# One mLSTM and RWKV layer on one core: v ahead of skip, the state product next to the scores, the k transposes behind them, the g rows on ScalarE's DMA queue

## The chip, the cores and the metric

The kernel runs on one core of a Trainium2 chip. The metric is the device time of one execution in microseconds (us). A core has the engines TensorE (PE in the rows, its weight loads PEld), VectorE (DVE), ScalarE (ACT), GpSimd (POOL) and SyncE (SP), each with a program of its own that it works off in order; they wait for each other by semaphores. A name with a q behind it (SPq) is the engine's queue of issued instructions.

## The reference

The input x has 16 sequences of 512 tokens and 256 features. Two blocks read the same normalised x, and both results are added to x. Shortened, with the layer norms' gains and the biases left out:

```python
xn = layernorm(x)
# block 1: mLSTM, 8 heads of 64
x_t, r_t = layernorm(xn) @ W_up_l.T, layernorm(xn) @ W_up_r.T
x_c = silu(causal_conv_feat(x_t))                 # 4 taps along the features
q, k, x_skip = x_c @ W_q.T, x_c @ W_k.T / 8, x_c @ W_skip.T
v, o = x_t @ W_v.T, sigmoid(x_t @ W_o.T)
i, f = 15 * tanh((x_c @ W_i.T) / 15), 15 * tanh((x_c @ W_f.T) / 15)
# scan over tokens, per head:
m_new = max(f + m, i); ie = exp(i - m_new); fe = exp(f - m_new + m)
c = fe * c + ie * outer(v, k); n = fe * n + ie * k
h = (c @ q) / max(n . q, 1)
out1 = ((layernorm_per_head(o * h) + x_skip) * silu(r_t)) @ W_down.T + xn
# block 2: RWKV channel mix
xr, xk = mix(xn, previous token's xn, mu_r), mix(xn, previous token's xn, mu_k)
out2 = sigmoid(xr @ W_r.T) * (square(relu(xk @ W_k.T)) @ W_v.T)
result = x + out1 + out2
```

## The kernel before

The scan is computed in chunks of 128 tokens (a tile). Within a chunk the outputs are a masked, decayed product of q and k (the scores) times v, plus q times a carried state; after the chunk the state is decayed and updated. A body `b` is one sequence of 512 tokens: two halves `h` of 256 tokens, and in each half two tiles `c`. 15 bodies run in a loop and the last one is written out. In each half the engines work on the two tiles of half h and, behind tile 1, on the front of half h + 1 (its normalised x, conv, gates, q, k and the channel mix).

**TensorE** (`body`, L951 to L969). For a tile it does the r product (in tile 1 the o product before it), the skip product, the scores (L845), the transposes of k (`k_tokens`, L854), in tile 1 the transposes of the next x (L745), the v product, then `numerators`: q times the state (L867) and scores times v (L874), both into one PSUM bank pair, and the state update (L884, not in the last tile of a sequence). The scores and the state product contract over 64 rows, two heads side by side in the array (64*128 in the rows); the other products use all 128 rows. Products with an F32R high and low half take three matmuls. `half_end` then does the conv (with a wait for x_low), the channel mix's k, the transposes of tile 0's result, the channel mix's r, o, the down projection of tile 0 (L751 on wd), gates, q, k, and so on.

**PSUM ring.** Four banks are handed out in a fixed order that `ring_order` writes down. A product takes the next bank and waits until the user four places before it has been emptied; the engine that empties a bank raises `ring_emptied`. The bank of the tile 0 down projection is the one that the channel mix's k held, which ScalarE empties with its Relu (L1048).

**VectorE** (`body`, L1530 to L1587). For tile 0: add r's bias (L1429), q_dec (q times the decays g, L1451 and L1452, with a wait for g's DMA), add skip's bias (L1440), weigh the scores (L1471), copy v with its bias (L1478), SiLU of r (L1434), weight k (L1461), gate_skip (L1444); then, when the numerators are there, the denominators (L1486), the decay of the state (L1490), the gated hidden values hid (L1496), the state update (L1505) and head statistics (L1511). For tile 1 the next x is normalised (L1296) after r; after k and v come x_low (L1305, the low half of the next x), mix (L1313, in half 0 alone, or L1311, and L1327), then the denominators, the decay (in half 0 alone), hid, mix_low twice (L1338), gate_skip, the statistics and the conv's SiLU (L1352), which ScalarE needs (L1023) ahead of the Relu at L1048.

**GpSimd** (`body`, L1244 to L1261). It masks the decays, multiplies sr by the gain (L1195, behind gate_skip), and then normalises the heads of the tile behind the statistics: small steps L1212 to L1225, then four steps over 128x512 (L1231, L1232, L1235, L1236). After tile 0's it forms the base of the next output (L1171, L1173).

**ScalarE and SyncE.** In the front, VectorE's gate rows give the arguments of two exponentials on ScalarE (`front_exps`, L1078 and L1079), which stand between the copies of q0 and q1. SyncE (`spread_rows`, L680) writes the row M to DRAM, reads it back to all partitions into `dec[0]` and `dec[1]` (four transfers), then writes the row g to DRAM, waits, and reads it back into `g_all` (two transfers): all on one DMA queue.

Of the kernel before, what the change touches and what calls it, by code (L numbers as in the profile page):

```python
# [24 lines left out]
def ring_order(kind):  # L25
# [8 lines left out]
    out = []  # L34
    for h in range(2):
        front = kind == "body" or h == 0
        out += [(p, h, 0) for p in ("r", "skip", "kt", "v")]
        out += [(p, h, 1) for p in ("o", "r", "skip", "kt")]
        out += [(p, h + 1, 0) for p in ("xf", "xa")] if front else []
        out += [("v", h, 1)]  # L40
# [31 lines left out]
def mlstm_rwkv_block(nc, x, ln_g, ln_b, mh_g, mh_b, W_up_l, b_up_l, W_up_r, b_up_r, W_down, b_down,  # L72
# [25 lines left out]
    with keep:  # L98
# [575 lines left out]
        def _(sp):  # L674
# [5 lines left out]
            def spread_rows(first, n):  # L680
# [13 lines left out]
                sp.wait_ge(exp_rows_ready, 2 * n + 2)  # L694
                if not first:
                    sp.wait_ge(g_spread, 32 * n)
                sp.dma_start(rows_dram[1], row_g[:]).then_inc(g_saved, 16)
                sp.wait_ge(g_saved, 16 * (n + 1))
                if not first:
                    sp.wait_ge(q_dec_ready, 2 * n)  # L700
                for j in range(2):
                    p = slice(HD * j, HD * (j + 1))
                    sp.dma_start(g_all[p], rows_dram[1][j:H:2, :].partition_broadcast(HD)).then_inc(g_spread, 16)
# [22 lines left out]
        def _(pe):  # L726
# [130 lines left out]
            def numerators(kind, b, h, c):  # L857
# [6 lines left out]
                for j in range(PAIRS):  # L864
                    for i in range(2):
                        p = slice(HD * i, HD * (i + 1))
                        pe.matmul(num_ps[:, i, j * HW:(j + 1) * HW], q_dec[p, j, :], state[p, j, :],  # L867
                                  start=j == 0, stop=False, skip_group_check=True)
                emptied(kind, b, ("v", h, c))
# [81 lines left out]
            def body(b, last):  # L951
                kind = "last" if last else "body"
                for h in range(2):
                    n = b * 2 + h
                    front = not (last and h == 1)
                    for c in range(2):
                        if c == 1:
                            tokens(kind, b, h, c, "o", xa_t[h], wo, KD)
                        tokens(kind, b, h, c, "r", xa_t[h], wr, KD)
                        tokens(kind, b, h, c, "skip", xc, ws, KP)  # L960
                        scores(b, h, c)
                        k_tokens(kind, b, h, c)
                        if c == 1 and front:
                            transposes_x(kind, b, h + 1, n + 1)
                        tokens(kind, b, h, c, "v", xa_t[h], wv, KD)
# [13 lines left out]
        def _(act):  # L979
# [92 lines left out]
            def front_exps(kind, b, r, n):  # L1072
# [6 lines left out]
                nc.scalar.activation(row_g[:], row_i[:], ACT.Exp).then_inc(exp_rows_ready, 1)  # L1079

# [9 lines left out]
            def front_rest(kind, b, r, n):  # L1090
# [3 lines left out]
                front_heads(kind, b, r, "q", 0)  # L1094
                front_exps(kind, b, r, n)
                front_heads(kind, b, r, "q", 1)
# [173 lines left out]
        def _(dve):  # L1270
# [259 lines left out]
            def body(b, last):  # L1530
                kind = "last" if last else "body"
                reset_state(b)
                for h in range(2):
# [7 lines left out]
                    for c in range(2):  # L1541
                        if c == 1:
                            add_bias(kind, b, h, 1, "o")
                        add_bias(kind, b, h, c, "r")
                        if c == 1 and front:
# [3 lines left out]
                        if c == 0:  # L1549
                            weigh_scores(b, h, 0)  # L1550
                            v_copy(kind, b, h, 0)
# [3 lines left out]
                        else:  # L1555
# [3 lines left out]
                            v_copy(kind, b, h, 1)  # L1559
# [81 lines left out]
```

## Time and profile before

| | us |
|---|---|
| median of 3 runs | 1681.54 |
| lowest and highest of them | 1680.63, 1681.85 |
| the profiled execution | 1682.08 |
| its span (first to last instruction) | 1680.3 |
| TensorE busy in it | 1636.9 |
| VectorE busy | 1264.2 |
| GpSimd busy | 1030.5 |
| ScalarE busy | 754.0 |

The granted TensorE clock was 0.993 of full speed over the span. One half takes some 50 us, one body some 100. In a row of the timeline the first number is the start, the second the time to the end of the last of the xN instructions in it; a matmul's own time includes its way through the array, so the cost of a group in a dense stream is read from one group's start to the next one's. The worked half is half 1 of a body in the middle of the span, from 835.98 on; half 0 of the same body is the one before it.

### The profile page before, as it was taken

The page shows a single profiled execution, that of the slowest core. Times are in us where ns is not written, and L with a number is a line of the kernel's source. Part 1 is how long each engine was busy: PE and PEld are TensorE (multiplying, and loading weights), DVE is VectorE, ACT ScalarE, POOL GpSimd, SP SyncE. Part 2 cuts the span into 40 slices and gives each one's busy share as a digit, 9 for nine tenths or more (in the row PEclk, how much of TensorE's full clock was granted, in tenths as well). Part 3 has the DMA queues.
Part 4 walks back from the last instruction along what each step waited for, and adds up shares of the span by engine and source line. Part 5 has one row for each costly group of instructions (what it writes and reads, how often), then busy time and mean ns, then how long its engine had stood idle before and what let it go on. Part 6 is the DMA issues. An engine that isn't in the chain of part 4 may idle for free.

```text
span 1680.3 us, 37020 instructions
## 1 busy us (share of the span) xinstructions
PE 1636.9 (97%) x12792; PEld 1458.7 (87%) x12792; DVE 1264.2 (75%) x2833; ACT 754.0 (45%) x1793; POOL 1030.5 (61%) x1506
## 2 busy tenths in 40 slices
PE   7899999999999999999999999999999999999996
PEld 5788888988889888888988889898888998888995
DVE  4587777787777787777787777788777778777774
ACT  3444345444445444444544444534444544434541
POOL 6175656675656666556666565666565667565665
PEclk9999999999999999999999999999999999999998
DMA  7101111101111101111101111101111110111110
GB/s 235 33 23 48 44 51 50 35 25 47 44 50 50 38 22 50 47 44 50 50 14 45 47 44 50 51 26 34 47 44 50 50 35 25 47 44 51 51 31 22
DMA packets 112396, 77.61 MB, mean 46 GB/s; under 512 B 7904, under 2 KB 108640, under 8 KB 112368
## 3 DMA queue, kind: packets, MB, share of 16 engines
q1 hardware_dynamic: 109904, 77.26, 16.0%
q10 hardware_dynamic: 2464, 0.01, 0.1%
q8 instruction: 14, 0.23, 0.1%
q14 instruction: 14, 0.11, 0.0%
HBM read 68.33 MB, written 8.91 MB: 46 GB/s over the span
## 4 chain that ended last, share of the span: by engine, by line
PE 81%; DVE 9%; issue 4%; DMA 1%; ACT 1%; POOL 1%; SPq 0%; POOLq 0%; ACTq 0%; DVEq 0%
PE ring L751 13%; PE ring L753 11%; PE ring L752 11%; PE ring L829 9%; PE ring L831 8%; PE ring L830 8%; PE num_ps L874 5%; PE sc_ps L845 4%; PE num_ps L867 3%; PE ring L854 2%; DVE mixed_lo L1338 2%; PE ring L745 2%; PE sc_ps L884 2%; DVE mixed L1327 2%; PE ring L895 1%
## 5 line engine op out<-in xcount | busy, mean ns | idle before, releaser
L1120 ACT ACTIVATE k_w<-sr 128x512 f32<-128x512 f32 x64 | 40.2, 629 | 325.7 <-DVE sr L1429 325.7
L1195 POOL TENSOR_TENSOR sr<-sr,mhg_all 128x512 f32<-128x512 f32 x64 | 82.1, 1283 | 147.7 <-DVE sk L1444 147.7
L1189 POOL TENSOR_SCALAR_AFFINE_SELECT dec<-dec 128x1024 f32<-128x1024 f32 x64 | 70.5, 1102 | 153.2 <-ACT dec L1112 153.1
L1112 ACT ACTIVATE dec<-dec,cols_aw 128x128 f32<-128x128 f32 x512 | 153.2, 395 | 0.0
L751 PE MATMUL ring<-xc_hi,wk_hi 128*128 128x256 f32 x512 | 148.0, 289 | 0.0
L753 PE MATMUL ring<-xc_hi,wq_lo 128*128 128x256 f32 x512 | 144.9, 283 | 0.0
L752 PE MATMUL ring<-xc_lo,wk_hi 128*128 128x256 f32 x512 | 144.8, 283 | 0.0
L751 PE MATMUL ring<-xc_hi,wq_hi 128*128 128x256 f32 x512 | 144.8, 283 | 0.0
L752 PE MATMUL ring<-xc_lo,wq_hi 128*128 128x256 f32 x512 | 144.8, 283 | 0.0
L753 PE MATMUL ring<-xc_hi,wk_lo 128*128 128x256 f32 x512 | 144.7, 283 | 0.0
L1181 POOL TENSOR_TENSOR base<-base,xa 128x512 f32<-128x512 f32 x32 | 41.5, 1297 | 152.1 <-DVE xa L1409 152.1
L874 PE MATMUL num_ps<-v_sb,dec 128*128 128x65 f32 x1024 | 127.9, 278 | 0.8 <-DVE v_sb L1478 0.7
L874 PEld LDWEIGHTS num_ps<-v_sb,dec 128*128 128x128 f32 x1024 | 119.1, 191 | 5.5 <-issue 1.2
L1225 POOL TENSOR_TENSOR mh_sc<-mh_sc,minus_half 128x8 f32<-128x8 f32 x64 | 105.5, 1648 | 5.0
L751 PEld LDWEIGHTS ring<-xc_hi,wk_hi 128*128 128x128 f32 x512 | 97.7, 191 | 5.3 <-ACT q_t L1086 5.0
L829 PE MATMUL ring<-ws_hi,xc_hi 128*128 128x512 f32 x256 | 100.3, 392 | 0.0
L831 PE MATMUL ring<-ws_hi,xc_lo 128*128 128x512 f32 x256 | 99.8, 390 | 0.0
L830 PE MATMUL ring<-ws_lo,xc_hi 128*128 128x512 f32 x256 | 99.5, 389 | 0.0
L752 PEld LDWEIGHTS ring<-xc_lo,wk_hi 128*128 128x128 f32 x512 | 97.8, 191 | 0.0
L753 PEld LDWEIGHTS ring<-xc_hi,wk_lo 128*128 128x128 f32 x512 | 97.8, 191 | 0.0
L753 PEld LDWEIGHTS ring<-xc_hi,wq_lo 128*128 128x128 f32 x512 | 97.6, 191 | 0.0
L751 PEld LDWEIGHTS ring<-xc_hi,wq_hi 128*128 128x128 f32 x512 | 97.5, 190 | 0.0
(246 smaller groups left out, 5654.1 us busy)
## 6 DMA issues: line engine op xcount, KB each, us to landing
dec<-row_scratch SPq DMA_DIRECT2D x128, 256.0 KB, 4.1
g_all<-row_scratch SPq DMA_DIRECT2D x64, 256.0 KB, 3.9
xin<-in_L_attn_x_dram SPq DMA_DIRECT2D x32, 256.0 KB, 2.7
out_dram<-base SPq DMA_DIRECT2D x64, 128.0 KB, 1.9
stage<-in_L_attn_W_q_dram SPq DMA_DIRECT2D x1, 1024.0 KB, 7.3
stage<-in_L_attn_W_k_dram SPq DMA_DIRECT2D x1, 1024.0 KB, 9.9
stage<-in_L_attn_W_v_dram SPq DMA_DIRECT2D x1, 1024.0 KB, 6.7
stage<-in_L_attn_W_o_dram SPq DMA_DIRECT2D x1, 1024.0 KB, 8.9
```

Of the source, the lines that this page charges most:

```text
L751: pe.matmul(dst, w[0], act[0], start=first, stop=False, skip_group_check=True)
L752: pe.matmul(dst, w[0], act[1], start=False, stop=False, skip_group_check=True)
L753: return pe.matmul(dst, w[1], act[0], start=False, stop=last, skip_group_check=True)
L829: pe.matmul(bank, lhs[0], w[0][:, k, :], start=k == 0, stop=False)
L830: pe.matmul(bank, lhs[0], w[1][:, k, :], start=False, stop=False)
L831: mm = pe.matmul(bank, lhs[1], w[0][:, k, :], start=False, stop=k == nk - 1)
L845: mm = pe.matmul(sc_ps[:, j, i * T:(i + 1) * T], k_t[p, i, t], q_t[p, i, t], start=i == 0, stop=True, skip_group_check=True)
L874: mm = pe.matmul(num_ps[:, i, j * HW:(j + 1) * HW], dec[c][:, i, j, :], v_sb[:, hd * HW:(hd + 1) * HW], start=False, stop=True, skip_group ...
L1112: ins = nc.scalar.activation(dec[c][:, j, i, :], dec[c][:, j, i, :], ACT.Exp, scale=-1.0, bias=cols_aw[:, c, hd:hd + 1])
L1189: nc.gpsimd.affine_select(out=d, in_=d, compare_op=ALU.is_ge, fill=0.0, base=0, pattern=[[0, H], [1, T]], channel_multiplier=-1).then_inc( ...
L1195: nc.gpsimd.tensor_tensor(sr[c][:], sr[c][:], mhg_all[:], ALU.mult).then_inc(gain_ready, 1)
L1225: link(nc.gpsimd.tensor_tensor(rstd, q, minus_half[:], ALU.pow))
```

## The change

On TensorE, v goes directly behind r, ahead of skip. The state product (L867) becomes a function of its own, `from_state`, and goes directly behind the scores; the k transposes follow it, directly ahead of the product of scores and v. In tile 1 the transposes of the next x go ahead of the scores. The ring's order follows this. On VectorE the v copy goes behind r's bias, ahead of the next x's normalisation. On ScalarE the copies of q1 go ahead of the two exponentials, and ScalarE itself then issues the DMA that writes the row g. SyncE reads g back between the two halves of `dec`.

```diff
@@ -34,10 +34,10 @@
     out = []
     for h in range(2):
         front = kind == "body" or h == 0
-        out += [(p, h, 0) for p in ("r", "skip", "kt", "v")]
-        out += [(p, h, 1) for p in ("o", "r", "skip", "kt")]
+        out += [(p, h, 0) for p in ("r", "v", "skip", "kt")]
+        out += [(p, h, 1) for p in ("o", "r", "v", "skip")]
         out += [(p, h + 1, 0) for p in ("xf", "xa")] if front else []
-        out += [("v", h, 1)]
+        out += [("kt", h, 1)]
         ahead = iter(FRONT)
         for end in HALF_END:
             if end:
@@ -691,16 +691,14 @@
                     for j in range(2):
                         rows = rows_dram[0][j:H:2, c * T:(c + 1) * T]
                         sp.dma_start(dec[c][:, j], rows.partition_broadcast(T)).then_inc(m_spread[c], 16)
-                sp.wait_ge(exp_rows_ready, 2 * n + 2)
-                if not first:
-                    sp.wait_ge(g_spread, 32 * n)
-                sp.dma_start(rows_dram[1], row_g[:]).then_inc(g_saved, 16)
-                sp.wait_ge(g_saved, 16 * (n + 1))
-                if not first:
-                    sp.wait_ge(q_dec_ready, 2 * n)
-                for j in range(2):
-                    p = slice(HD * j, HD * (j + 1))
-                    sp.dma_start(g_all[p], rows_dram[1][j:H:2, :].partition_broadcast(HD)).then_inc(g_spread, 16)
+                    if c == 0:
+                        sp.wait_ge(g_saved, 16 * (n + 1))
+                        if not first:
+                            sp.wait_ge(q_dec_ready, 2 * n)
+                        for j in range(2):
+                            p = slice(HD * j, HD * (j + 1))
+                            sp.dma_start(g_all[p], rows_dram[1][j:H:2, :].partition_broadcast(HD)
+                                         ).then_inc(g_spread, 16)
 
             def body(b, last):
                 for h in range(2):
@@ -854,7 +852,7 @@
                     mm = pe.transpose(bank[:, j * T:(j + 1) * T], k_t[:, j, c * T:(c + 1) * T], ident[:])
                 mm.then_inc(filled, 1)
 
-            def numerators(kind, b, h, c):
+            def from_state(b, h, c):
 
                 t = tile_of(b, h, c)
                 if h == 0 and c == 0:
@@ -866,6 +864,9 @@
                         p = slice(HD * i, HD * (i + 1))
                         pe.matmul(num_ps[:, i, j * HW:(j + 1) * HW], q_dec[p, j, :], state[p, j, :],
                                   start=j == 0, stop=False, skip_group_check=True)
+
+            def numerators(kind, b, h, c):
+
                 emptied(kind, b, ("v", h, c))
                 for i in range(2):
                     pe.wait_ge(sc_emptied[i], sc_free(b, h, c, 1, i))
@@ -957,12 +958,13 @@
                         if c == 1:
                             tokens(kind, b, h, c, "o", xa_t[h], wo, KD)
                         tokens(kind, b, h, c, "r", xa_t[h], wr, KD)
+                        tokens(kind, b, h, c, "v", xa_t[h], wv, KD)
                         tokens(kind, b, h, c, "skip", xc, ws, KP)
-                        scores(b, h, c)
-                        k_tokens(kind, b, h, c)
                         if c == 1 and front:
                             transposes_x(kind, b, h + 1, n + 1)
-                        tokens(kind, b, h, c, "v", xa_t[h], wv, KD)
+                        scores(b, h, c)
+                        from_state(b, h, c)
+                        k_tokens(kind, b, h, c)
                         numerators(kind, b, h, c)
                         if not (h == 1 and c == 1):
                             state_update(kind, b, h, c)
@@ -1077,6 +1079,10 @@
                     act.wait_ge(cols_ready, n)
                 nc.scalar.activation(rows_aw[32:32 + H, :], row_f[:], ACT.Exp).then_inc(exp_rows_ready, 1)
                 nc.scalar.activation(row_g[:], row_i[:], ACT.Exp).then_inc(exp_rows_ready, 1)
+                act.wait_ge(exp_rows_ready, 2 * n + 2)
+                if kind != "first":
+                    act.wait_ge(g_spread, 32 * n)
+                act.dma_start(rows_dram[1], row_g[:]).then_inc(g_saved, 16)
 
             def front_heads(kind, b, r, use, j):
 
@@ -1092,8 +1098,8 @@
                 front_gates_low(kind, b, r, n)
                 front_gates(kind, b, r)
                 front_heads(kind, b, r, "q", 0)
+                front_heads(kind, b, r, "q", 1)
                 front_exps(kind, b, r, n)
-                front_heads(kind, b, r, "q", 1)
                 front_heads(kind, b, r, "k", 0)
 
             def gt_copy(kind, b, h, c):
@@ -1542,13 +1548,13 @@
                         if c == 1:
                             add_bias(kind, b, h, 1, "o")
                         add_bias(kind, b, h, c, "r")
+                        v_copy(kind, b, h, c)
                         if c == 1 and front:
                             x_normalise(kind, n + 1)
                         q_decayed(kind, b, h, c)
                         skip(kind, b, h, c)
                         if c == 0:
                             weigh_scores(b, h, 0)
-                            v_copy(kind, b, h, 0)
                             silu_r(b, h, 0)
                             k_weighted(kind, b, h, 0)
                             gate_skip(b, h, 0)
@@ -1556,7 +1562,6 @@
                             silu_r(b, h, 1)
                             weigh_scores(b, h, 1)
                             k_weighted(kind, b, h, 1)
-                            v_copy(kind, b, h, 1)
                             if front:
                                 x_low(kind, b, h + 1, n + 1, h2)
                                 mix(kind, b, h + 1, n + 1, h2)
```

## Rows read from the trace of the kernel before

**Rows 1.** The page's first part: busy us, share of the span, instructions.
```profile
PE 1636.9 (97%) x12792; PEld 1458.7 (87%) x12792; DVE 1264.2 (75%) x2833; ACT 754.0 (45%) x1793; POOL 1030.5 (61%) x1506
```

**Rows 2.** The waits: waiter, releaser, us in total, times, longest.
```profile
PE ring L751 <- ACT kact L1048: 12.3, 15, 0.9
...
ACT rows_aw L1078 <- DVE row_i L1400: 159.4, 32, 5.1
...
DVE carry L1451 <- DMA g_all<-row_scratch: 71.6, 32, 3.2
```

**Rows 3.** TensorE's timeline, half 1, tile 0: start, us, instruction.
```profile
835.98 0.40 PE L829 MATMUL ring<-wr_hi,xa_t_hi 128*128 128x512 f32 x1
...
837.39 0.40 PE L829 MATMUL ring<-ws_hi,xc_hi 128*128 128x512 f32 x1
...
840.23 1.16 PE L845 MATMUL sc_ps<-q_t,k_t 64*128 64x128 f32 x16
841.32 0.66 PE L854 MATMUL ring<-ident,k_t 128*128 128x128 f32 x4
841.73 0.48 PE L829 MATMUL ring<-wv_hi,xa_t_hi 128*128 128x512 f32 x1
...
843.30 1.11 PE L867 MATMUL num_ps<-state,q_dec 64*128 64x65 f32 x16
844.34 2.00 PE L874 MATMUL num_ps<-v_sb,dec 128*128 128x65 f32 x16
846.27 0.69 PE L884 MATMUL sc_ps<-v_sb,k_w 128*64 128x65 f32 x16
```

**Rows 4.** TensorE's timeline, half 1: tile 1's scores, and tile 0's down projection.
```profile
852.60 1.16 PE L845 MATMUL sc_ps<-q_t,k_t 64*128 64x128 f32 x16
...
867.94 0.36 PE L751 MATMUL ring<-wd_hi,gt_hi 128*128 128x256 f32 x1 [0.78 <-ACT kact L1048]
```

**Rows 5.** The chain that ended last, half 1, tile 1: start, us, what.
```profile
854.35 0.87 PE ring L745 x8
```

**Rows 6.** VectorE's timeline, half 1, tile 0.
```profile
841.80 1.28 DVE L1471 TENSOR_TENSOR dec<-sc_ps,dec 128x512 f32<-128x512 f32 x2
843.40 0.69 DVE L1478 TENSOR_TENSOR v_sb<-ring,bv_all 128x512 f32<-128x512 f32 x1 [0.32 <-PE ring L831]
...
844.83 0.69 DVE L1461 TENSOR_TENSOR k_w<-ring,cols_aw 128x512 f32<-128x512 f32 x1
845.43 0.68 DVE L1444 TENSOR_TENSOR sk<-sk,sr 128x512 f32<-128x512 f32 x1
...
846.46 1.31 DVE L1490 TENSOR_TENSOR state<-state,carry 128x260 f32<-128x260 f32 x1
```

**Rows 7.** GpSimd's timeline, half 1: the gain step and the base additions.
```profile
846.20 1.28 POOL L1195 TENSOR_TENSOR sr<-sr,mhg_all 128x512 f32<-128x512 f32 x1 [2.65 <-DVE sk L1444]
...
859.92 1.30 POOL L1171 TENSOR_TENSOR base<-xin,xf 128x512 f32<-128x512 f32 x1
861.30 1.62 POOL L1173 TENSOR_TENSOR base<-base,bd_all 128x512 f32<-128x512 f32 x1
```

**Rows 8.** VectorE's timeline, half 1, tile 1.
```profile
857.25 0.68 DVE L1305 TENSOR_TENSOR xa_t_lo<-ring,xa_t_hi 128x512 fp32r<-128x512 f32 x1
...
859.78 0.74 DVE L1496 SCALAR_TENSOR_TENSOR hid<-th_o,num_ps 128x256 f32<-128x256 f32 x2
860.44 1.33 DVE L1338 TENSOR_TENSOR mixed_lo<-mixed,mixed_hi 128x512 fp32r<-128x512 f32 x1
...
863.38 0.68 DVE L1444 TENSOR_TENSOR sk<-sk,sr 128x512 f32<-128x512 f32 x1
```

**Rows 9.** VectorE's and GpSimd's timelines, half 0 of the same body, tile 1.
```profile
807.68 0.77 DVE L1313 TENSOR_TENSOR mixed<-one_mu,xf_last 128x4 f32<-128x4 f32 x1
808.50 1.27 POOL L1236 TENSOR_TENSOR hid<-hid,sk 128x512 f32<-128x512 f32 x1
...
811.10 1.36 POOL L1173 TENSOR_TENSOR base<-base,bd_all 128x512 f32<-128x512 f32 x1
```

## The prediction

> **What bounds the kernel now.** I read the page first, then the waits, then the timelines of one half engine by engine. TensorE is busy 97% of the span [rows 1], and its matmul order is one fixed list, so its own time is the floor. In the waits its largest steady entry is one place: the c = 0 down projection waits for ScalarE's Relu (L1048), 12.3 us in 15 places, 0.8 us each, once per body [rows 2]. That wait is the end of a chain: v copy, x_low, mix, mix_low, gate_skip, statistics and SiLU on VectorE, then ScalarE, then TensorE at 867.94 [rows 4]. So there are two limits a few tenths apart: TensorE's own list, and VectorE's chain behind tile 1's scores. A change gains only if it shortens both.
>
> VectorE's chain is longer than its work. mix_low at 860.44 takes 1.33 us and ends at 861.76, 0.55 after POOL's first base addition has ended (859.92 + 1.30 = 861.22) [rows 7, 8]; its partner ends 0.55 after POOL's second one. In tile 0 the state decay starts at 846.46, takes 1.31 and ends 0.29 after POOL's gain step (846.20 + 1.28 = 847.48) [rows 6, 7]. The step that was issued later stands still until the other engine's step is over.
>
> The Trainium skill states this as a rule ("SBUF — State Buffer", section "Who interferes with whom": whichever of the two engines' steps starts first holds the shared port pair for its whole instruction). The trace agrees, with 0.55 and 0.29 us behind POOL's ends. It speaks against counting on TensorE's saving, since any shift changes who is first.
>
> **The change part by part, on TensorE.** No matmul is added or removed. In tile 0 from r to the end of the numerators it takes 846.27 - 835.98 = 10.29 us [rows 3]. In the new order: r 1.41 (837.39 - 835.98); v behind r, 1.40 like r, against 1.57 now (843.30 - 841.73), since it no longer stands between 64-row products; skip 2.84 as now; scores 1.09 now, 1.00 without the change to full rows behind it (16 products whose steps are 0.11 a pair, and 0.1 for the first pair, an estimate from 1.16 for the whole group); state product 1.04 now, 0.99 entered from a 64-row product; k transposes 0.41 now, 0.49 in front of the numerators; numerators 1.93 now, 1.88 entered from a full-row product. Sum 10.01: 0.28 saved. The transposes can cost 0.41 to 0.66 (their gap and their row), the two joins between 0 and 0.1 each, so the bounds are 0.1 and 0.4. I take 0.28. Tile 1 saves the same; the next x's eight transposes (0.87 [rows 5]) only change place. 64 tiles x 0.28 = 18 us if nothing else were late.
>
> The Trainium skill has a rule for the first part ("TensorEngine Tiling (Array Packing)", Key Properties: a change of tiling mode drains the engine). By that rule alone the sum would be those 18 us; the rows that follow make most of it a wait.
>
> **VectorE and the next x.** What the chain starts from comes later. Tile 1's scores start 5.72 behind the o product now (852.60 [rows 4] against 846.27 + 0.61, the state update's 0.69 [rows 3] less the last product's way through the array, an estimate); v (1.40) and the x transposes (0.87) now go first, so they start 7.99 behind it. The o product starts 0.28 earlier, at 846.60, so scores are at 854.59 instead of 852.60. The k transposes end behind 1.00 + 0.99 + 0.41 more, and are seen some 0.3 later, at 857.28; then k_weighted takes 0.60 (845.43 - 844.83 [rows 6]), and x_low begins at 857.88 against 857.25 [rows 8]: 0.63 later, with TensorE 0.5 earlier. All that v's earlier copy saves VectorE is spent waiting. x transposes earlier help nothing: x_low stands behind k_weighted in VectorE's program.
>
> **POOL, by issue order.** In tile 0 weighing starts with the end of the scores; these now start at 835.98 + 1.41 + 1.40 + 2.84 = 841.63, their last product 0.90 later, and VectorE sees it some 0.3 after that, at 842.83. Weighing to k_weighted is 844.83 - 841.80 = 3.03 now, less the v copy (0.69) and its wait (0.32 [rows 6]): 2.02. So k_weighted is at 844.85 and gate_skip at 845.45, 0.02 later than now, and the gain step on POOL with it, at 846.22. The state decay follows the numerators: 846.46 - 0.28 = 846.18. Now POOL is first by 0.26; afterwards VectorE is, by 0.04. If so the decay takes 0.3 to 0.4 (an estimate: 1.31 less the wait), hid and the statistics are 1.2 earlier, and POOL's norm with them. Of that I let POOL lose 0.35, an estimate, to the next-x normalisation and q_dec, which move behind the v copy and into its norm's small steps, so its base additions start 0.85 earlier and end at 861.80 (861.30 + the 1.36 that this step takes unhindered [rows 9] = 862.66, less 0.85).
>
> Then in half 1 mix_low is asked for at 860.44 + 0.63 = 861.07, ends at 861.80 + 0.55 = 862.35, and its partner starts 0.08 before that and takes 0.60: gate_skip at 862.87 against 863.38 [rows 8], 0.5 earlier. TensorE's list is also 0.5 shorter, so its 0.8 wait stays. In half 0 two more steps are caught: L1313, asked for at 808.31, finds POOL's last norm step (808.50 - 0.85 = 807.65, to 808.92) and ends there, against 807.68 + 0.77 = 808.45 now [rows 9]; and the decay waits for the second base addition (811.10 + 1.36 - 0.85 = 811.61), ends at 811.90, then hid (0.74 [rows 8]) and mix_low, at 812.56 + 0.68 = 813.24 against 812.46 + 0.55 = 813.01: 0.2 later. A body gains 0.5 - 0.2 = 0.3; 15.5 bodies give 4.7 us, and the last half, with no front behind it, 0.3. About 5 us.
>
> **What costs nothing, and its cover.** q1's copies ahead of the exponentials, and the new DMA issue behind them on ScalarE: ScalarE stands still 5.0 us per half there (159.4 in 32 [rows 2]). Behind the new issue are k0's copies and the gt copy, which q1's copies no longer stand before; without that cover the price is one issue, an estimate of under 0.5 us. g's rows skip dec's traffic on SP's queue; VectorE's wait for them (71.6 us in 32, 2.2 each [rows 2]) goes, and what is late next is v and then skip, from TensorE, so nothing is gained. SP now holds dec's second half behind g; its exponentials come later by that much, and tile 1's weighing, 15 us on, covers it. The state product waits for q_dec, which is over a microsecond ahead in both tiles. The state update waits for k_weighted, which ends 0.4 ahead in tile 0; if that cover is gone, each 0.1 is 3 us in all. TensorE's four banks turn as before from the conv on.
>
> **Rivals.** (B) POOL stays first in tile 0, by those 0.04 us: the decay ends at the gain step's end as now, POOL's norm and base additions keep their times, both mix_lows end as now, and all of TensorE's saving becomes a longer wait at L751: about 1682. For it: the margin is as small as the rounding of the rows. (C), slower: POOL first in tile 0, but its norm a few tenths earlier because the next-x steps have moved out of its way. It decides at 0.2: then the last norm step (808.50) starts before L1313 (808.31), which waits to 809.5 instead of ending at 808.45, 1.0 later; mix, decay and mix_low follow, of which the earlier base additions give back 0.3. That is 0.75 a body in half 0 and 0.1 in half 1: 0.85 x 15.5 = 13 us, 1695. For it: nothing but POOL's own luck holds L1313 free now. (D) POOL's base additions end before mix_low is asked for (another 0.75 earlier): the chain is shorter than TensorE's list and the whole 18 us come, 1664. Against it: POOL's rows leave little idle time in the norm. That the change doesn't do what it says I see only in the joins, bounded above.
>
> **How the numbers follow.** The profiled execution took 1682.08 (span 1680.3), 0.5 over the median of the runs shown, 1681.54. The forecast is 1682.1 - 5 = 1677. Chances: forecast 0.40 (its own range 1670 to 1680), B 0.20, C 0.23, D 0.12, a late state update or other loss 0.05. A measurement can tell about 0.2%, 3.4 us. Faster: D and most of the forecast, 0.46. Same: B and the rest of it, 0.27. Slower: 0.27. The range 1665 to 1695 reaches from D to C.
>
> **What would show it.** In the profile after: v at 1.40 and no LDWEIGHTS gap ahead of the state product (the step on TensorE); the c = 0 decay starting ahead of POOL's gain and taking under 0.5 (the order); x_low 0.6 later within its half and the L1048 wait as long or longer (the chain). Wrong would be: a decay still of 1.3 us (B or C), L1313 of over 1 us (C), no wait at L751 (D), or a wait of the state update for k_weighted.

## The result: 29 us faster, where 5 were forecast

The changed kernel takes **1652.42 us** (median, 1650.76 to 1652.74) against 1681.37 for the kernel before beside it: ratio 0.9822, 95% interval 0.9809 to 0.9836. The profiled execution took 1652.64, its span 1650.9, at a granted clock of 0.993 in both kernels. The direction was right. The size was not: 1652 lies below the range of 1665 to 1695.

The page's first part, after (busy us, share of the span, instructions), to be read against [rows 1]: TensorE does the same 12792 products in 26.9 us less busy time.

```profile
PE 1610.0 (98%) x12792; PEld 1459.7 (88%) x12792; DVE 1215.9 (74%) x2833; ACT 762.8 (46%) x1793; POOL 1023.5 (62%) x1506
```

The waits, after (waiter, releaser, us in total, times, longest), against [rows 2]. TensorE's wait for ScalarE's Relu is gone, and so is VectorE's for g; ScalarE's wait ahead of the exponentials fell from 159.4 to 67.4; most of the rest is now a wait for q1's product (ACT q_t, 65.5). New are a wait of TensorE for mix_low, 0.5 us once per body, one of ScalarE of 0.4 ahead of k's copies, behind the DMA issue (13.5 in 31), and one of ScalarE for dec's second half, which nobody on the path waits for.

```profile
PE ring L749 <- DVE mixed_lo L1344: 7.6, 16, 0.5
...
ACT dec L1118 <- DMA dec<-row_scratch: 75.7, 32, 3.1
ACT rows_aw L1080 <- DVE row_i L1406: 67.4, 31, 2.2
```

TensorE's timeline of half 1 of the same body, after (start, us, instruction), against [rows 3, 4]. All times here are 14.40 us earlier than in those rows, counted from the half's first r.

```profile
821.58 0.39 PE L827 MATMUL ring<-wr_hi,xa_t_hi 128*128 128x512 f32 x1
...
822.98 0.40 PE L827 MATMUL ring<-wv_hi,xa_t_hi 128*128 128x512 f32 x1
...
824.38 0.39 PE L827 MATMUL ring<-ws_hi,xc_hi 128*128 128x512 f32 x1
...
827.19 1.16 PE L843 MATMUL sc_ps<-q_t,k_t 64*128 64x128 f32 x16
828.19 1.01 PE L865 MATMUL num_ps<-state,q_dec 64*128 64x65 f32 x16
829.12 0.66 PE L852 MATMUL ring<-ident,k_t 128*128 128x128 f32 x4
829.62 1.90 PE L875 MATMUL num_ps<-v_sb,dec 128*128 128x65 f32 x16
831.45 0.69 PE L885 MATMUL sc_ps<-v_sb,k_w 128*64 128x65 f32 x16
...
845.87 0.39 PE L749 MATMUL ring<-xa_t_hi,wc_hi 128*128 128x256 f32 x1
...
852.52 0.36 PE L749 MATMUL ring<-wd_hi,gt_hi 128*128 128x256 f32 x1
```

From r to the end of the numerators it is now 831.45 - 821.58 = 9.87 us, against 10.29. The down projection at 852.52 starts with no wait shown, 1.02 earlier in its half than the 867.94 of [rows 4]. In front of the convolution's second half (845.87) a short wait has come: its bank is the one that the mix still reads.

**Where the 29 us came from.** Taking the time from the first product of each group on TensorE to the first of the next, as a mean over 25 halves from the middle of the span (half 0 and half 1 apart, then added), a body took 100.10 before and takes 98.26 now. That is 1.84 us, and times 15.5 bodies 28.5. By group:

| per body (two halves) | us |
|---|---|
| the four tiles, 0.41 each: scores, state product, numerators 0.10 each, v 0.17, skip of tile 1 0.10; against it k transposes of tile 0 +0.08, x transposes +0.17 in tile 1 | -1.64 |
| the wait at the c = 0 down projection (its o group 2.36 to 1.64) | -0.72 |
| new waits from the convolution to the channel mix's k (3.13 to 3.57, 2.92 to 3.31, 1.44 to 1.53) | +0.92 |
| from hid's transposes of c = 1 to k's second product (0.53 to 0.36, twice) | -0.36 |

That is 1.80; k's second product, 0.02 shorter in each half, is the rest. The first line is the new order of the products, the next two are the chain on VectorE, the last is ScalarE's order. The experiments take them apart.

### The profile page after: what moved, and what is told of

Its sections match the earlier page's. It is cut to its first block, busy times and chain, and to the rows that moved or that the text cites. A ratio compares the mean times of both kernels' runs of the same rounds, so it can differ in the third digit from the quotient of the medians.

```text
span 1650.9 us, 37020 instructions
## 1 busy us (share of the span) xinstructions
PE 1610.0 (98%) x12792; PEld 1459.7 (88%) x12792; DVE 1215.9 (74%) x2833; ACT 762.8 (46%) x1793; POOL 1023.5 (62%) x1506
## 4 chain that ended last, share of the span: by engine, by line
PE 89%; DVE 5%; issue 1%; POOL 1%; ACT 0%; POOLq 0%; DVEq 0%; ACTq 0%
PE ring L749 15%; PE ring L750 13%; PE ring L751 13%; PE ring L827 9%; PE ring L828 9%; PE ring L829 9%; PE num_ps L875 5%; PE sc_ps L843 4%; PE num_ps L865 3%; PE ring L852 2%; PE ring L896 2%; PE ring L743 2%; DVE mixed L1333 2%; PE sc_ps L885 1%; PE ring L798 1%
## 5 line engine op out<-in xcount | busy, mean ns | idle before, releaser
L1118 ACT ACTIVATE dec<-dec,cols_aw 128x128 f32<-128x128 f32 x512 | 156.7, 392 | 78.2 <-DMA dec<-row_scratch 75.7
L1201 POOL TENSOR_TENSOR sr<-sr,mhg_all 128x512 f32<-128x512 f32 x64 | 88.5, 1383 | 156.6 <-DVE sk L1450 156.6
L751 PE MATMUL ring<-xc_hi,wq_lo 128*128 128x256 f32 x512 | 145.0, 283 | 0.0
L751 PE MATMUL ring<-xc_hi,wk_lo 128*128 128x256 f32 x512 | 144.7, 283 | 0.0
L875 PE MATMUL num_ps<-v_sb,dec 128*128 128x65 f32 x1024 | 121.5, 272 | 0.4 <-DVE dec L1477 0.4
L1231 POOL TENSOR_TENSOR mh_sc<-mh_sc,minus_half 128x8 f32<-128x8 f32 x64 | 109.9, 1717 | 5.0
L1477 DVE TENSOR_TENSOR dec<-sc_ps,dec 128x512 f32<-128x512 f32 x128 | 82.5, 686 | 30.7 <-PE sc_ps L843 30.7
L751 PEld LDWEIGHTS ring<-xc_hi,wk_lo 128*128 128x128 f32 x512 | 97.5, 190 | 0.0
L751 PEld LDWEIGHTS ring<-xc_hi,wq_lo 128*128 128x128 f32 x512 | 97.2, 190 | 0.0
```

Source lines behind the costliest of these rows:

```text
L751: return pe.matmul(dst, w[1], act[0], start=False, stop=last, skip_group_check=True)
L875: mm = pe.matmul(num_ps[:, i, j * HW:(j + 1) * HW], dec[c][:, i, j, :], v_sb[:, hd * HW:(hd + 1) * HW], start=False, stop=True, skip_group ...
L1118: ins = nc.scalar.activation(dec[c][:, j, i, :], dec[c][:, j, i, :], ACT.Exp, scale=-1.0, bias=cols_aw[:, c, hd:hd + 1])
L1201: nc.gpsimd.tensor_tensor(sr[c][:], sr[c][:], mhg_all[:], ALU.mult).then_inc(gain_ready, 1)
L1231: link(nc.gpsimd.tensor_tensor(rstd, q, minus_half[:], ALU.pow))
L1477: nc.vector.tensor_tensor(dec[c][:, j], sc_ps[:, j, :].rearrange("p (i t) -> p i t", i=PAIRS), dec[c][:, j], ALU.mult).then_inc(sc_emptied ...
```

## The experiments

### Orders alone, queues alone

**e1, the orders alone** (TensorE, VectorE and the turn of the banks as after; ScalarE and SP as before):

```diff
-                front_heads(kind, b, r, "q", 1)
                 front_exps(kind, b, r, n)
+                front_heads(kind, b, r, "q", 1)
...
-                act.dma_start(rows_dram[1], row_g[:]).then_inc(g_saved, 16)
+                sp.dma_start(rows_dram[1], row_g[:]).then_inc(g_saved, 16)
```

> The changed orders on TensorE and VectorE with the ring, without the change on ScalarE and SyncE (exponentials between q0 and q1, all row transfers on SyncE's queue, g last). Theory: the gain has two independent parts, the orders (a tile 0.41 us shorter on TensorE, the down projection's wait gone, a new wait of some 0.4 behind the conv) and the place of q1's copies (0.2 per half at the last k product). This kernel has the first alone: 1652 + 31 x 0.2 = 1658. Rival, the earlier g rows carry it: within 5 us of 1681. Second rival, the parts need each other: above 1665.

Measured: 1658.16 (1656.88 to 1659.3), ratio 0.9848 (0.9827 to 0.9869). The theory's number. Against after, only one group of TensorE differs, hid's transposes of c = 1: 0.53 in both halves as before, against 0.36.

**e2, the other half alone**: the kernel before with g on the second queue and q1's copies ahead, TensorE's order untouched.

```diff
                 front_heads(kind, b, r, "q", 0)
+                front_heads(kind, b, r, "q", 1)
                 front_exps(kind, b, r, n)
-                front_heads(kind, b, r, "q", 1)
...
-                sp.dma_start(rows_dram[1], row_g[:]).then_inc(g_saved, 16)
+                act.dma_start(rows_dram[1], row_g[:]).then_inc(g_saved, 16)
```

> The kernel before with the change on ScalarE and SyncE alone: q1's copies ahead of the exponentials, g written by ScalarE, read back between the halves of dec. Theory: 0.2 per half at the last k product, which takes the bank that q1's copy empties: 1681 - 6 = 1675, and VectorE's wait for g gone without further effect. Rival, as predicted blind (nothing gained): 1681. Rival, g's earlier landing carries more: below 1670.

Measured: 1670.68 (1670.4 to 1671.84), ratio 0.9924 (0.9904 to 0.9945): 10 us, not nothing as the prediction had it. Hid's transposes of c = 1 are at 0.36 here too. All groups together are 0.48 a body shorter, 7 us. Of the other 3, 2 lie ahead of the loop: its first r starts at 132.52 in this profile and at 134.49 in that of before. That start differs by 1.3 between the two profiles of the changed kernel too (133.66 and 132.37), so those 2 are not shown to be the edit's.

**e3, q1's copies alone**:

```diff
                 front_heads(kind, b, r, "q", 0)
-                front_exps(kind, b, r, n)
                 front_heads(kind, b, r, "q", 1)
+                front_exps(kind, b, r, n)
```

> The kernel before with nothing but q1's copies ahead of the exponentials; all transfers stay on SyncE's queue. Theory: all of the gain of the run before is the bank that q1's copy empties, so 1675, equal to it within 2 us. Rival, the second queue is what pays: 1681.

Measured: 1679.13 (1675.86 to 1687.96), ratio 0.9999 (0.9979 to 1.0019). No difference. In its profiled execution the gap at hid's transposes went (0.36), but the state product, which needs q_dec and so g, took over 1.045 us in 17 of 64 tiles, up to 1.47. Before it was 7 of 64, in e2 and after none, in e1 one, by 0.10 over its usual 0.94. This profile is of the fastest of the ten runs, so what the slower ones lost is not shown.

**e12, the queue alone**, q1's copies behind it, SyncE as in e2:

```diff
                 nc.scalar.activation(row_g[:], row_i[:], ACT.Exp).then_inc(exp_rows_ready, 1)
+                act.wait_ge(exp_rows_ready, 2 * n + 2)
...
+                act.dma_start(rows_dram[1], row_g[:]).then_inc(g_saved, 16)
...
                 front_heads(kind, b, r, "q", 1)
```

> The kernel before with g's rows written by ScalarE and read back between the halves of dec, q1's copies behind the exponentials as before. Theory: the state product no longer waits for g now and then (1.2 us in the profile before, more in others), but the wait of the last k product for q1's bank stays: 1675 to 1680, with less spread than the kernel before. Rival, the queue carries all of the 10 us of both: 1670.

Measured: 1696.98 (1696.78 to 1697.32), ratio 1.0091 (1.0074 to 1.0107): 16 us **slower**. TensorE's longest steady wait is a new one, and ScalarE's timeline shows what it stands behind:

```profile
PE ring L749 <- ACT q_t L1088: 15.3, 31, 0.6
```

```profile
836.41 0.33 ACTq L1081 DMA_DIRECT2D row_scratch<-row_i  x1
836.86 0.84 ACT L1088 ACTIVATE q_t<-ring,q_bias 128x256 f32<-128x256 f32 x2 [0.48 <-ACT row_i L1077]
```

The DMA's issue and the wait ahead of it put q1's copies 0.48 later, and hid's transposes of c = 1 go from 0.53 and 0.54 to 1.13 and 1.07. The same wait stood in the trace of before, on the weight loads, among rows that the prediction didn't read:

```profile
PEld ring L751 <- ACT q_t L1086: 5.0, 29, 0.2
```

So the two edits need each other. Neither is a gain alone (q1 -1, within its scatter, and the queue +16); together they are worth 10 on the old order, and 6 on the new one (1658.16 against 1652.42).

### TensorE's order

**e6, the two 64-row products apart again**, all else as after:

```diff
                         scores(b, h, c)
-                        from_state(b, h, c)
                         k_tokens(kind, b, h, c)
+                        from_state(b, h, c)
```

> The changed kernel with the k transposes between the scores and the state product, so that the two 64-row products are apart again; v stays behind r. Theory: each tile pays 0.2 for two more changes between 64 and 128 rows, 64 x 0.2 = 13 us, of which k_weighted and x_low, 0.9 earlier on their input, give back up to 0.2 per half, 6 us: 1658 to 1665. Rival, the tile's gain came from v's place: 1652 within 3.

Measured: 1675.77 (1674.95 to 1677.02), ratio 0.9977 (0.9967 to 0.9987): 24 us over after, where 6 to 13 were expected. TensorE's timeline of this kernel, one tile:

```profile
838.89 1.16 PE L843 MATMUL sc_ps<-q_t,k_t 64*128 64x128 f32 x16
839.98 0.66 PE L852 MATMUL ring<-ident,k_t 128*128 128x128 f32 x4
840.56 1.11 PE L865 MATMUL num_ps<-state,q_dec 64*128 64x65 f32 x16
841.60 2.00 PE L875 MATMUL num_ps<-v_sb,dec 128*128 128x65 f32 x16
843.53 0.69 PE L885 MATMUL sc_ps<-v_sb,k_w 128*64 128x65 f32 x16
```

Scores 1.09, transposes 0.58, state product 1.04, numerators 1.93: 0.08 to 0.11 more each than after's 1.00, 0.50, 0.93, 1.83. Means over all tiles give 0.39 a tile, times 64 is 25 us, and the groups behind the numerators are as in after. So the whole of the extra time lies in the four groups at the two joins between 64-row and full-row products that are put back, about 0.2 for each join.

**e7, v back behind the k transposes**, with scores and state product still side by side:

```diff
                         tokens(kind, b, h, c, "r", xa_t[h], wr, KD)
-                        tokens(kind, b, h, c, "v", xa_t[h], wv, KD)
...
                         k_tokens(kind, b, h, c)
+                        tokens(kind, b, h, c, "v", xa_t[h], wv, KD)
                         numerators(kind, b, h, c)
```

> The changed kernel with v behind the k transposes again, on TensorE, in the ring and on VectorE; the state product stays next to the scores. Theory: TensorE's 24 us come from the two 64-row products standing side by side alone, v's place costs or gives TensorE nothing, and x_low stands behind the v copy instead of behind k_weighted at about the same time: 1652 within 4. Rival, v ahead of skip is what frees VectorE's chain: 1660 or more.

Measured: 1717.21 (1715.6 to 1718.82), ratio 1.021 (1.0193 to 1.0227): 65 us over after. The waits and the timeline name the main cause:

```profile
PE num_ps L875 <- DVE v_sb L1484: 54.7, 64, 0.9
```

```profile
858.12 0.48 PE L827 MATMUL ring<-wv_hi,xa_t_hi 128*128 128x512 f32 x1
...
860.63 1.99 PE L875 MATMUL num_ps<-v_sb,dec 128*128 128x65 f32 x16 [0.86 <-DVE v_sb L1484]
```

The numerators read v from its copy. Before, the state product stood between v and the numerators and covered that copy (843.30 to 844.34 in [rows 3]). Beside the scores it covers nothing, and v has to go elsewhere: its move behind r is the condition of the adjacency.

Some 13 of the 65 us come by way of the clock. The granted clock was 0.984 in this run, against 0.993 in after. Eight times in the loop, each time some 2 us behind the 0.86 us wait of a tile 0, it stands for 3.4 us at the lower of its two levels (1.2 of 2.4 GHz). A stretch's us, busy us of PE, PEld, DVE, ACT and POOL, granted clock, DMA:

```profile
349.90:353.30 3.40, 3.40 (x22) 2.73 (x20) 3.40 (x13) 0.00 (x0) 1.67 (x3) 0.51 0.00 0
```

The products of o step by 0.42 us in it instead of 0.23, and such a half is 1.5 to 1.9 us longer than the others of its kind. In after, the loop has no such stretch.

### VectorE and GpSimd

**e4, the decay behind hid**, so that the near tie with POOL's gain step falls the other way:

```diff
-                if not (h == 1 and c == 1):
-                    nc.vector.tensor_tensor(state[:], state[:], carry[:].unsqueeze(2).to_broadcast([T, PAIRS, HW]),
-                                            ALU.mult).then_inc(state_decayed, 1)
...
                 ins.then_inc(num_emptied, 1)
+                if not (h == 1 and c == 1):
+                    nc.vector.tensor_tensor(state[:], state[:], carry[:].unsqueeze(2).to_broadcast([T, PAIRS, HW]),
+                                            ALU.mult).then_inc(state_decayed, 1)
```

> The changed kernel with the state decay behind the two hid steps on VectorE, so that in tile 0 it is issued some 0.6 us behind POOL's gain step instead of 0.1 ahead of it. Theory: the decay again ends 0.3 behind the gain step, statistics and POOL's norm come 0.9 later, the base additions hold mix_low, and TensorE waits 0.5 to 0.9 longer per half: 1667 to 1680. Rival, the order of these two steps doesn't matter: 1652 within 3.

Measured: 1653.46 (1653.11 to 1654.05), ratio 0.9824 (0.9803 to 0.9844), the same as after. VectorE's and POOL's timelines of this kernel show the decay held again, to 0.29 behind the gain's end (832.32 against 832.03):

```profile
831.31 1.01 DVE L1503 TENSOR_TENSOR state<-state,carry 128x260 f32<-128x260 f32 x1
```

```profile
830.74 1.29 POOL L1201 TENSOR_TENSOR sr<-sr,mhg_all 128x512 f32<-128x512 f32 x1 [2.07 <-DVE sk L1450]
```

Half 1 became 0.39 longer and half 0 0.28 shorter.

**e5, the kernel before with POOL's gain behind the norm's small steps**, asks the same from the other side:

```diff
-                    gain(b, h, 0)
                     scaled = norm_scale(b, h, 0)
+                    gain(b, h, 0)
                     norm(b, h, 0, *scaled)
```

> The kernel before with GpSimd's gain step of tile 0 behind the small norm steps, so that it no longer stands beside VectorE's state decay. Theory: the decay takes 0.4 instead of 1.3, statistics and norm are 0.9 earlier, the gain takes 1.3 of it back unless the norm has to wait anyway, and the down projection's wait of 0.7 per body shrinks by at most 0.3: 1674 to 1680. Rival, the decay's stand decides the chain: 1668.

Measured: 1682.61 (1681.42 to 1685.18), ratio 1.001 (1.0 to 1.0019). In the grouped lines the decay's mean falls from 1262 ns to 647, and the time does not move. But this kernel can't tell what the tie is worth: POOL's power step comes 1.6 earlier in its half, the gain step of 1.60 now stands behind it, and the base additions start where they did (23.95 us into half 1, before 23.94).

**e8, the base additions behind tile 1's norm**, out of mix_low's way (their waits for the stored output stay where they were):

```diff
                     if front:
-                        front_base(kind, n + 1, (h + 1) % 2)
+                        for j in range(2):
+                            pool.wait_ge(out_stored[j], 16 * (n + 1))
                     gain(b, h, 1)
                     norm(b, h, 1, *norm_scale(b, h, 1))
                     if front:
+                        front_base(kind, n + 1, (h + 1) % 2)
```

> The changed kernel with GpSimd's two base additions behind tile 1's norm, so that they no longer stand beside mix_low. Theory: what is left of the wait at the channel mix's k product (some 0.4 per half) is mix_low waiting for these additions; it goes, 31 x 0.4 = 12 us: 1640. Rival, the wait is VectorE's own work (x_low behind the k transposes): 1652 within 3.

Measured: 1667.67 (1666.38 to 1668.31), ratio 0.9926 (0.9901 to 0.995): 16 us over after, against the expected gain. The new waits behind the convolution did shrink (3.57 to 2.94, 3.31 to 3.21). But the additions now meet the gate rows. VectorE's timeline, then POOL's, then TensorE's waits, of this kernel:

```profile
870.01 1.33 DVE L1392 TENSOR_TENSOR rows_aw<-row_i,row_F 8x256 f32<-8x256 f32 x1
871.28 1.50 DVE L1393 TENSOR_TENSOR row_M<-row_m,row_F 8x256 f32<-8x256 f32 x1
872.81 0.41 DVE L1402 TENSOR_TENSOR row_f<-rows_aw,row_M 8x256 f32<-8x256 f32 x1
```

```profile
869.39 1.68 POOL L1173 TENSOR_TENSOR base<-xin,xf 128x512 f32<-128x512 f32 x1
871.15 1.35 POOL L1175 TENSOR_TENSOR base<-base,bd_all 128x512 f32<-128x512 f32 x1
```

```profile
PE ring L749 <- DVE gt_lo L1350: 23.1, 33, 1.8
```

Two steps of the kind that takes 0.41 at 872.81 take 1.33 and 1.50, and end 0.27 and 0.28 behind POOL's additions (871.07 and 872.50); the exponentials and the gt copy behind them are late, and TensorE waits for gt_lo in every half. The state update also waits for k_weighted now, 5.7 us in 15 places.

**e9, the next x's normalisation ahead of the v copy** on VectorE, all else as after:

```diff
                         add_bias(kind, b, h, c, "r")
-                        v_copy(kind, b, h, c)
                         if c == 1 and front:
                             x_normalise(kind, n + 1)
+                        v_copy(kind, b, h, c)
```

> The changed kernel with the next x's normalisation ahead of the v copy on VectorE, directly behind r's bias, where it stood before. New theory, after the decay's place proved to matter little: GpSimd's small norm steps of tile 0 run freely now because the normalisation and q_dec have moved behind them, and this is what brings the base additions forward. With it back, the small steps are held again by some 0.6, the base additions come later, mix_low with them, and TensorE waits 0.3 to 0.6 more per half: 1660 to 1671. Rival, the down projection's wait went for TensorE's reasons alone: 1652 within 3.

Measured: **1642.08** (1641.47 to 1642.38), ratio 0.9775 (0.9751 to 0.9798): 10 us faster than after, against the expectation, and the best version here. VectorE's and POOL's timelines of after, in half 1 ahead of the base additions:

```profile
837.17 0.41 DVE L1302 TENSOR_SCALAR xf<-xin,ln_mv,ln_sc 128x256 f32<-128x256 f32 x1
...
838.53 0.68 DVE L1458 TENSOR_TENSOR q_dec<-q_t,g_all 128x512 f32<-128x512 f32 x1
...
839.89 0.77 DVE L1440 SCALAR_TENSOR_TENSOR sr<-k_w,sr 128x512 f32<-128x512 f32 x1
```

```profile
836.80 1.80 POOL L1231 TENSOR_TENSOR mh_sc<-mh_sc,minus_half 128x8 f32<-128x8 f32 x1
838.68 1.44 POOL L1237 TENSOR_TENSOR hid<-hid,mh_sc 128x512 f32<-128x512 f32 x1
840.19 1.37 POOL L1238 TENSOR_TENSOR hid<-hid,mh_sc 128x512 f32<-128x512 f32 x1
```

and the same stretch with the normalisation ahead:

```profile
831.52 0.69 DVE L1458 TENSOR_TENSOR q_dec<-q_t,g_all 128x512 f32<-128x512 f32 x1
...
833.68 1.55 DVE L1440 SCALAR_TENSOR_TENSOR sr<-k_w,sr 128x512 f32<-128x512 f32 x1
...
840.25 1.28 DVE L1344 TENSOR_TENSOR mixed_lo<-mixed,mixed_hi 128x512 fp32r<-128x512 f32 x2
```

```profile
830.75 1.69 POOL L1231 TENSOR_TENSOR mh_sc<-mh_sc,minus_half 128x8 f32<-128x8 f32 x1
832.52 1.04 POOL L1237 TENSOR_TENSOR hid<-hid,mh_sc 128x512 f32<-128x512 f32 x1
833.64 1.04 POOL L1238 TENSOR_TENSOR hid<-hid,mh_sc 128x512 f32<-128x512 f32 x1
...
839.02 1.29 POOL L1179 TENSOR_TENSOR base<-base,bd_all 128x512 f32<-128x512 f32 x1
```

In after, q_dec starts 0.15 ahead of POOL's first large norm step, silu is under way when the second begins, and both norm steps stretch from 1.04 to 1.44 and 1.37. With the normalisation ahead, q_dec falls into POOL's power step and holds nothing, and silu is itself held (1.55), where it has time until the scores. The last base addition ends at 840.31 as mix_low is asked for at 840.25, and mix_low's mean falls from 748 ns to 680. On TensorE the groups from the convolution to the down projection lose 0.64 a body (3.57 to 3.23, 3.31 to 3.21, 1.53 to 1.42, 1.64 to 1.55), times 15.5 is 9.9 us: the whole gain.

**e10, on top of e9, without the k transposes of a sequence's last tile**, whose state nobody reads (their use of a bank and the k_weighted behind them go too; only TensorE's lines are shown):

```diff
-                        k_tokens(kind, b, h, c)
+                        if not (h == 1 and c == 1):
+                            k_tokens(kind, b, h, c)
```

> The kernel with the normalisation ahead of the v copy (1642), and without k's transposes and k_weighted in the last tile of each sequence, whose state is never used. Theory: TensorE no longer waits for VectorE there, so its list is the time, 16 x 0.5 = 8 us less: 1634. Rival, VectorE's chain is as long as TensorE's list: 1640 or more.

Measured: 1652.21 (1650.71 to 1652.79), ratio 0.9825 (0.9809 to 0.9841): 10 us slower than with them. One use of the four banks fewer makes 53 a body instead of 54, and the banks are counted from 0 in each body, so its first r now takes the bank that the last down projection has just filled:

```profile
PE ring L827 <- DVE base L1525: 7.8, 15, 0.5
```

The group ahead of that r goes from 1.54 to 2.21, more than the 0.49 that the transposes had cost.

**The changed kernel once more**, beside e8 and e9:

> The changed kernel once more, on the chip of the next three runs, as their reference: 1652 within 2 by every theory.

Measured: 1651.81 (1650.02 to 1652.64), ratio 0.9834 (0.981 to 0.9857).

## Why the prediction was wrong in size

**TensorE's term was mis-sized.** It was 0.28 a tile with bounds of 0.1 and 0.4; it is 0.41, or 26 us instead of 18. v (1.40), scores (1.00) and transposes (0.50) came out as forecast. The state product is 0.93, not 0.99, the numerators 1.83, not 1.88, and skip 2.81, not 2.84. The sum gave the two joins that go less than their full price; e6 shows about 0.2 for each, some 0.1 on either side of it.

**"TensorE's list is also 0.5 shorter, so its 0.8 wait stays" failed.** The chain shortened by more than TensorE's list. VectorE's timeline in half 1, after, against [rows 6, 8], and POOL's against [rows 7]:

```profile
831.69 0.42 DVE L1496 TENSOR_TENSOR state<-state,carry 128x260 f32<-128x260 f32 x1
...
843.28 0.68 DVE L1311 TENSOR_TENSOR xa_t_lo<-ring,xa_t_hi 128x512 fp32r<-128x512 f32 x1
...
846.47 1.57 DVE L1344 TENSOR_TENSOR mixed_lo<-mixed,mixed_hi 128x512 fp32r<-128x512 f32 x2
847.96 0.68 DVE L1450 TENSOR_TENSOR sk<-sk,sr 128x512 f32<-128x512 f32 x1
```

```profile
831.78 1.48 POOL L1201 TENSOR_TENSOR sr<-sr,mhg_all 128x512 f32<-128x512 f32 x1 [2.65 <-DVE sk L1450]
...
844.22 1.29 POOL L1177 TENSOR_TENSOR base<-xin,xf 128x512 f32<-128x512 f32 x1
845.59 1.29 POOL L1179 TENSOR_TENSOR base<-base,bd_all 128x512 f32<-128x512 f32 x1
```

With 14.40 added for the half's start: x_low is 0.43 later, not 0.63. The tie came out as forecast, VectorE first by 0.09 and the decay 0.42. But the base additions start 1.30 earlier, not 0.85, so that the second pair of steps is barely held, and gate_skip is 1.02 earlier, not 0.5. So the prediction's own sign of D, no wait at L751, came. TensorE reaches the down projection's place 0.34 earlier (two tiles at 0.41, less 0.48 of new waits). If the Relu moves with gate_skip, the 0.78 of [rows 4] shrinks by 1.02 - 0.34 = 0.68; the o group, which ends with this wait, shrank by 0.72 (2.36 to 1.64, against 1.55 in e9 and 1.40 in e7). The failed term is the 0.35 us of POOL's loss, an estimate: the loss was nothing in sum (the statistics came 1.25 earlier, the base additions 1.30). The norm's small steps stayed ahead of the moved VectorE steps, since the power step had started (836.80) when the normalisation began (837.17); from the first step behind the statistics (L1222) to the first large one POOL needs 4.40 us, 0.75 less than before. What the moved steps did hold was the two large norm steps, 0.40 and 0.33; e9 takes that away and yields another 10 us.

**Half 0: the catches were right, their price was not.** VectorE's timeline there, then POOL's, after, against [rows 9]:

```profile
794.24 0.41 DVE L1319 TENSOR_TENSOR mixed<-one_mu,xf_last 128x4 f32<-128x4 f32 x1
...
796.41 1.11 DVE L1496 TENSOR_TENSOR state<-state,carry 128x260 f32<-128x260 f32 x1
...
798.11 1.28 DVE L1344 TENSOR_TENSOR mixed_lo<-mixed,mixed_hi 128x512 fp32r<-128x512 f32 x2
```

```profile
795.93 1.30 POOL L1179 TENSOR_TENSOR base<-base,bd_all 128x512 f32<-128x512 f32 x1
```

The decay's catch came as forecast: the second base addition ends at 797.23 (795.93 + 1.30) and the decay, asked for at 796.41, at 797.52; hid and mix_low follow. The Trainium skill's rule ("SBUF — State Buffer", "Who interferes with whom") holds here, where POOL's steps work on 128x512; in its power step on 128x8 it does not (e9). But the half begins at 771.94 against 785.85, 13.91 earlier, and with that added all of it lies some 0.5 before the forecast, since POOL does: the decay ends at 811.43 (forecast 811.90), the first mix_low at 812.70 (813.24; before 813.01). So it is 0.3 earlier than before, not 0.2 later. L1313, now L1319, is caught too: it ends 0.03 behind POOL's last norm step (793.35 + 1.27 = 794.62), after 0.41, where it takes 0.15 in e9; with 13.91 added that is 808.56, forecast 808.92. Over 1, the sign of C, it does not take. TensorE, 0.8 ahead of its old times, meets that mix_low with the 0.5 us of the waits above.

**"Nothing is gained" from the queues failed.** It cost g's wait and q1's copies on their own engines and did not ask what q1's copy frees: a bank that k's second product takes. That is 0.18 a half, 5.6 us in all, and it needs g's issue to stand behind the copy (e12).

**v's move** was costed as a drain saved. e7 shows that beside the new place of the state product it is worth far more as the cover of the v copy: 65 us, some 52 by the wait and what follows from it at the full clock, 13 by the stretches at the lower one.

The rival nearest to the result was D, 1664, by its size; its condition, base additions ended before mix_low is asked, is half met in after (846.88 against 846.47) and nearly met in e9 (840.31 against 840.25). B and C did not come: the decay went first. e4 shows that this tie decides little in the changed kernel, since half 0 gives back most of what half 1 loses; for the kernel before it is not shown, as e5 moves the gain step along.

**Left open**: why the kernel before scattered from 1676 to 1686 beside e2, which took 1670.4 to 1671.8 there. The state product's late g was seen in single profiles only. What the rest of e9's waits at the convolution (3.23 and 3.21 against 2.94 and 2.92 in e7) would give was not tried.

## What to carry to other kernels

Price a change of row mode by the time from one group's first product to the next group's, and look what stood between a product and its reader before you move it away: two like products side by side pay only if the copy between them finds another cover. When a copy or a DMA issue moves on an engine, ask which bank that engine's next copy frees and who takes it, since here each of two edits was nothing or a loss alone and a gain with the other. Two engines that hold each other's steps are best tuned by moving the step that has time into the other's long step, and by trying both directions: here the same kind of move gave -10 and +16 us.

## What the runs showed of the hardware that was not expected

- A join between 64-row and full-row products costs about 0.2 us, half of it on each side: 0.39 us a tile for the two that e6 puts back. The Trainium skill ("TensorEngine Tiling (Array Packing)", Key Properties) says that a change of mode drains the engine, and the trace agrees with these 0.2 us.
- VectorE's q_dec (two inputs in SBUF) ran 0.69 us unhindered inside POOL's power step on 128x8 (830.75 to 832.44 in e9), while POOL's steps of 1.3 us on 128x512 held VectorE's to some 0.3 us beyond their ends (e4, e8). Here, then, POOL's long step on a small tile was a place where VectorE could run.
- A DMA's issue from ScalarE is not free there: 0.33 us of its sequencer, and 0.48 us in which the engine stood idle ahead of the next copy, the wait for its own exponential included (the two rows of e12 above). In e12 that 0.48 cost TensorE 0.53 to 0.60 a half.
- Short waits of TensorE came with a lower clock. With 0.86 us of standing still in each tile (e7) the granted clock fell to its lower level eight times for 3.4 us each, which cost 13 us; with the same products and without that wait (after) it stayed at the higher level through the loop. Why it fell in these 8 halves and not in the others is open.
